# Two layer borders of a four-layer graph network: centring x earlier, reordering copies and transposes, Relu on another engine

**Trace summary.** One profiled execution on the slowest core, in us unless ns is written; L12 is line 12 of the kernel. 1 busy time (PEld: TensorE's weight loads), 2 busy tenths in 40 slices (PEclk: granted clock), 3 DMA queues, 4 the chain that ended last, 5 costly groups with the idle time before them and its releaser, 6 DMA issues.

```text
span 972.2 us, 18079 instructions
## 1 busy us (share of the span) xinstructions
PE 893.5 (92%) x7000; PEld 333.3 (34%) x7000; DVE 712.9 (73%) x1190; ACT 556.9 (57%) x995; POOL 533.9 (55%) x660
## 2 busy tenths in 40 slices
PE   6899999999999999999999799999979887899981
PEld 6733222222222222222222532333333335555650
DVE  4655557887878877887878678411559778999986
ACT  2689657666656656666656487100130165788853
POOL 3367659889898888988887010000000034688841
PEclk9679999999999999999999879999969866999986
DMA  8671211121212102111000000000000000000000
GB/s 171 155 133 38 56 59 40 31 69 36 74 33 69 37 23 75 41 60 42 27 14 23 2 1 1 1 2 1 1 1 1 1 0 0 1 1 1 1 1 22
DMA packets 23036, 32.65 MB, mean 34 GB/s; under 512 B 14587, under 2 KB 14715, under 8 KB 21926
## 3 DMA queue, kind: packets, MB, share of 16 engines
q1 hardware_dynamic: 20646, 23.11, 8.4%
q0 software_dynamic: 2304, 8.39, 4.7%
HBM read 38.58 MB, written 1.29 MB: 41 GB/s over the span
## 4 chain that ended last, share of the span: by engine, by line
PE 74%; DVE 17%; issue 4%; ACT 3%; DMA 0%; POOL 0%; DVEq 0%; ACTq 0%
PE ps L1486 23%; PE ps L1496 11%; PE ps L1670 9%; PE ps L1473 6%; DVE big L499 5%; PE ps L1465 4%; PE ps L1618 3%; PE ps L1739 2%; PE ps L1728 2%; PE ps L1342 2%; DVE big L932 2%; DVE big L496 2%; PE ps L1453 1%; DVE big L637 1%; PE ps L1749 1%
## 5 line engine op out<-in xcount | busy, mean ns | idle before, releaser
L637 DVE COPY_PREDICATED big<-mask,ps 128x512 f32<-128x512 uint8 x512 | 341.7, 729 | 113.9 <-PE ps L1473 109.4
L447 POOL TENSOR_SCALAR big<-big 128x512 f32<-128x512 f32 x512 | 356.7, 713 | 77.0 <-PE ps L1496 74.8
L1124 ACT ACTIVATE ps<-ps 128x512 f32<-128x512 f32 x512 | 268.8, 583 | 146.3 <-PE ps L1465 146.0
L1486 PE MATMUL ps<-big 128*32 128x512 f32 x2048 | 254.7, 602 | 0.0
L473 POOL TENSOR_TENSOR big<-big 128x512 f32<-128x512 f32 x34 | 56.3, 1657 | 262.3 <-ACT big L1269 262.3
L1496 PE MATMUL ps<-big 128*32 128x512 f32 x1024 | 135.4, 601 | 0.0
L1465 PE MATMUL ps<-op_r,op_l 18*128 18x512 bf16 x512 | 112.5, 385 | 5.5 <-DVE big L637 3.8
L1486 PEld LDWEIGHTS ps<-big 128*32 128x32 f32 x2048 | 53.7, 109 | 120.1 <-issue 109.8
L1473 PE MATMUL ps<-op_r,op_l 9*128 9x512 bf16 x512 | 74.9, 389 | 0.8 <-ACT ps L1124 0.5
L1728 PE MATMUL ps<-big 66*128 66x512 f32 (+3 forms) x160 | 73.5, 595 | 2.1 <-DVE big L496 2.1
L1473 PEld LDWEIGHTS ps<-op_r,op_l 9*128 9x128 bf16 x512 | 18.2, 91 | 154.5 <-ACT ps L1124 108.8
(11 more groups left out here) (308 smaller groups left out, 1109.2 us busy)
## 6 DMA issues: line engine op xcount, KB each, us to landing
big<-max_scratch SPq DMA_DIRECT2D x8, 1024.0 KB, 4.9
big<-rden_scratch SPq DMA_DIRECT2D x30, 256.0 KB, 3.3
big<-in_adj_dram POOLq DMA_DIRECT2D x12, 512.0 KB, 9.7
op_l<-split_scratch SPq DMA_DIRECT2D x56, 36.0 KB
op_r<-split_scratch SPq DMA_DIRECT2D x56, 36.0 KB
work<-in_adj_dram POOLq DMA_DIRECT2D x2, 512.0 KB, 13.5
h_nat<-in_adj_dram POOLq DMA_DIRECT2D x2, 512.0 KB, 11.9
x_nat<-in_x_dram SPq DMA_DIRECT2D x1, 512.0 KB, 4.8
```

The lines of the kernel that those rows point to most:

```text
L447: pool.tensor_scalar(ring[:, k % RING, :], vrow[:, head % 2, i0:i0 + HALF], HUGE, g0[:, head, jt:jt + 1], ALU.min, ALU.max).then_inc(s["ba ...
L637: dve.copy_predicated(ring[:, k % RING, :], mask[:, jt, i0:i0 + HALF], ps[:, slot("tile", k), :])\
L1124: act.activation(ps[:, at_slot, :], ps[:, at_slot, :], ACT.Relu, scale=-1.0).then_inc(s["relus"], 1)
L1486: m = pe.matmul(ps[32 * w:32 * (w + 1), MAIN, :], vp[:, head, jt + w // 2, 32 * (w % 2):32 * (w % 2 + 1)], ring[:, (u + w // 2) % RING, :] ...
```

**Starting point.**

- median of 3 runs: 975.49 us (974.43 to 976.28)
- profiled execution: 974.21 us, span 972.2 us
- TensorE busy: 893.5 us, 92%
- VectorE busy: 712.9 us, 73%
- ScalarE busy: 556.9 us, 57%
- GpSimd busy: 533.9 us, 55%
- mean granted TensorE clock: 0.927

**Task.**

```python
# layer 1
h = h - h.mean(-1); h = h / norm(h)
a = adj * softmax((h @ w_k) @ (h @ w_q).T / sqrt(8)); a = a / a.sum(-1)
x = x + (a + a@a/2 + (a@a)@(a@a)/6) @ h
# layer 2, on h = relu(layernorm(x))
Wh = h @ W
e = leaky_relu((Wh @ a1)[:, None] + (Wh @ a2)[None, :])
x = x + elu(softmax(where(adj > 0, e, -9e15)) @ Wh)
# layer 3, on h = relu(layernorm(x)): hyperbolic messages
logs = logmap(h_j, h_i) for every pair      # needs all pair distances
x = x + expmap(sum_j(adj * logs), h)
```

**Patch.** In layer 1 the mean is taken from x after the second application, into a place of its own (`x_cent`): what the last application adds has rows of mean zero, so `work = Y/6 + x_cent` is already centred. The last addition to x itself is made once for all blocks behind the loop. Squares and the last Y go to places in op_l and op_r. The variance goes to the root without a copy of its own. ScalarE copies the third quarter of hT ahead of its last root, and TensorE takes that quarter's products ahead of `row_scores(1)` and `turn_h(3)`.

In layer 2 to 3, `turn_out(0)` stands behind step 0 of the second half rather than behind step 2, `turn_left(0)` ahead of step 6 rather than behind it, and `turn_left(1)` at k = 5 rather than 4. ScalarE makes the Relu of both halves, and the second half's scaled copy (`rden`), which VectorE made.

```diff
-        Y = [y[:, :, :], h[:, :, 0:D], y[:, :, :], h[:, :, 0:D]]
+        kq_home = [v[:, b, :].bitcast(F32).rearrange("p (t d) -> p t d", t=NT) for v in (op_l, op_r) for b in range(2)]
+        Y = [y[:, :, :], h[:, :, 0:D], y[:, :, :], kq_home[0]]
+        x_cent, y_sq = kq_home[1], kq_home[2]
...
+                if n == 1:
+                    link(dve.reduce_sum(stat[:, 0, :], x[:, :, :], AX.X))
+                    link(dve.scalar_tensor_tensor(x_cent, bc(stat[:, 0, :]), -1.0 / D, x[:, :, :], ALU.mult, ALU.add))
             for c in range(BLOCKS):
...
-                link(dve.scalar_tensor_tensor(x[:, of, :], Y[APPS - 1][:, of, :], 1.0 / 6.0, x[:, of, :], ALU.mult, ALU.add))
-                layer_norm_of(of, "hc_ready")
+                link(dve.scalar_tensor_tensor(work[:, of, :], Y[APPS - 1][:, of, :], 1.0 / 6.0, x_cent[:, of, :], ALU.mult, ALU.add))
+                link(tt(y_sq[:, of, :], work[:, of, :], work[:, of, :], ALU.mult))
+                link(dve.reduce_sum(stat[:, 1, of], y_sq[:, of, :], AX.X))
+                ts(stat[:, 4, of], stat[:, 1, of], 1.0 / D, LN_EPS, ALU.mult, ALU.add).then_inc(s["ln_var"], 1)
+                root_of_four(stat[:, 2, of], stat[:, 4, of], of)
+                dve.scalar_tensor_tensor(h[:, of, 0:D], work[:, of, :], 0.0,
+                                         stat[:, 2, of].unsqueeze(2).to_broadcast([P, TB, D]), ALU.max, ALU.mult)\
+                    .then_inc(s["hc_ready"], 1)
+            link(dve.scalar_tensor_tensor(x[:, :, :], Y[APPS - 1], 1.0 / 6.0, x[:, :, :], ALU.mult, ALU.add))
...
-                dve.wait_ge(s["part_in"], 3 * b + 2)
-                ts(h[:, of, 0:D], work[:, of, :], 0.0, None, ALU.max).then_inc(s["part_in"], 1)
...
-            def scaled_part(b):
-                dve.wait_ge(s["g_read_b"], 2 * b + 1)
-                ts(rden[0:DX, b * TW:(b + 1) * TW], lhs3[0:DX, b * TW:(b + 1) * TW], minus2, None, ALU.mult).then_inc(s["g_read"], 1)
+            def scaled_part():
+                dve.wait_ge(s["g_read_b"], 1)
+                ts(rden[0:DX, 0:TW], lhs3[0:DX, 0:TW], minus2, None, ALU.mult).then_inc(s["g_read"], 1)
...
-                elif k == 6:
-                    scaled_part(1)
...
                 if c >= 2:
                     hT_out(c - 2)
+                if c == 3:
+                    hT_out(2)
                 root(3 + c, slice(c * TB, (c + 1) * TB))
             act.preload_act_table_set("natural_log_exp_and_others")
-            hT_out(2)
             hT_out(3)
...
+                act.activation(h[:, of, 0:D], work[:, of, :], ACT.Relu).then_inc(s["relus"], 1)
                 act.activation(elu[:, of, :], work[:, of, :], ACT.Square).then_inc(s["part_out"], 1)
...
+                if b == 1:
+                    act.activation(rden[0:DX, TW:2 * TW], ps[0:DX, 6:8, :].rearrange("p b n -> p (b n)"), ACT.Copy, scale=minus2)\
+                        .then_inc(s["g_read"], 1)
...
             row_scores(0)
+            values2(2)
             row_scores(1)
             turn_h(3)
-            values2(2)
             values2(3)
...
                 if b == 1:
-                    pe.wait_ge(s["g_read_b"], 3)
+                    pe.wait_ge(s["g_read"], 2)
...
+                    if b == 1 and jp == NT // 2 - 2:
+                        turn_left(0)
                     pe.wait_ge(s["gated"], b * NT + 2 * jp + 2)
...
-                    if b == 1 and jp == 2:
+                    if b == 1 and jp == 0:
                         turn_out(0)
                     if b == 1 and jp == NT // 2 - 2:
-                        turn_left(0)
                         turn_right(0)
...
-                elif k == 4:
+                elif k == 5:
                     turn_left(1)
```

More of the change, by code:

```diff
@@ L525, in sum_squares @@
                 link(dve.reduce_sum(dst, scratch, AX.X))
[L527 to L539, removed]
             def layer_norm(signal=None):
@@ L846, in activate @@
                     .then_inc(s["part_in"], 1)
-                dve.wait_ge(s["part_in"], 3 * b + 1)
+                dve.wait_ge(s["part_in"], 2 * b + 1)
                 link(dve.scalar_tensor_tensor(x[:, of, :], work[:, of, :], 0.0, x[:, of, :], ALU.max, ALU.add))
@@ L904, in _ @@
                         .then_inc(s["gated"], 1)
-            scaled_part(0)
+            scaled_part()
             top2 = (1.0 - 1e-5) ** 2
@@ L1217, in exp_part @@
             def exp_part(b):
-                act.wait_ge(s["part_in"], 3 * b + 1)
+                act.wait_ge(s["part_in"], 2 * b + 1)
                 act.activation(elu[:, rows_of(b), :], work[:, rows_of(b), :], ACT.Exp).then_inc(s["part_out"], 1)
@@ L1224, in squares_part @@
                 of = rows_of(b)
-                act.wait_ge(s["part_in"], 3 * b + 2)
+                act.wait_ge(s["part_in"], 2 * b + 2)
+                act.activation(h[:, of, 0:D], work[:, of, :], ACT.Relu).then_inc(s["relus"], 1)
                 act.activation(elu[:, of, :], work[:, of, :], ACT.Square).then_inc(s["part_out"], 1)
-                act.wait_ge(s["part_in"], 3 * b + 3)
+                act.wait_ge(s["relus"], TILES0 + BLOCKS + b + 1)
                 act.activation(relu2[:, of, :], h[:, of, 0:D], ACT.Square).then_inc(s["part_out"], 1)
```

**After the run.** Run time went down by 1.5%.

The changed kernel takes 960.28 us (median of 4 runs, 959.38 to 961.26) against 974.96 us (973.07 to 976.28) for the kernel before it: ratio 0.9851, interval 0.983 to 0.9872. Timed again later, unedited, it took 964.12 us (958.6 to 964.83) against 973.98 us: ratio 0.9883, interval 0.9853 to 0.9913.

What follows compares the result with a forecast made beforehand. The kernel was taken to be bound by a chain of hand-overs where the change acts, and after about 827 us by VectorE. Terms of 3.0, 4.5 and 4.0 us sum to 11.5 us: 975.5 - 11.5 = 964.0 us, range 959.5 to 969.0.

Steps and rivals of the forecast that it cites:

- Layer 1 to 2: First of three terms: shorter VectorE path behind the last sums, third quarter's copy and products sooner; 3.0 us saved.
- Layer 2 to 3: Second of three terms: first half's sums turned two steps sooner, so most of the wait there goes; 4.5 us saved.
- Layer 3, second half: Third of three terms: next distances come ahead of the left turn, VectorE loses the 1.53 us Relu; 4.0 us saved.
- The far side: ScalarE's added copy and new gaps keep TensorE at half clock some five more layer-3 tiles, about 977.5 us; slower 0.04.

**Why the prediction was right, and where its terms were off.**

The forecast was 964.0 us, 11.5 us less than before, in a range of 959.5 to 969.0. The measured 960.28 us lies in it, and so does the 964.12 us of the later timing. The main cause is the one forecast: waits that TensorE's fixed order put into the hand-overs between the engines are gone. In the traces (eight profiles, of the two kernels and of variants with one part put back), from the last sums of layer 1 to the end, the kernel went from 264.9 us to 254.0 and, in a second profile, 254.6 us, 10.3 to 10.9 us less. The largest part, 4.3 us where it acts, is the first half's output turn (`turn_out(0)`) placed two steps sooner. With that turn alone put back the kernel took 967.04 us against 964.12 us, VectorE again stood 4.58 us and TensorE 2.90 us, and from the last sums to the end the trace was 2.7 us longer (257.3 against 254.6 us), the same in a second profile. The intervals of the timed runs overlap, so this rests on the traces. Put back one at a time, the output turn, the second half's left turn and the border of layer 1 to 2 lengthen the trace from the last sums on by 2.7, 3.2 and 2.5 us; the 1.8 us that are left of 10.3 us match what the work moved to ScalarE and the first half's left turn brought (1.35 and 0.48 us, below). The sum came close in part by luck: the first term was 1.1 to 2.0 us too large and the second 1.1 us too small.

- **Layer 1 to 2, forecast 3.0 us, measured 1.0 to 1.9 us net.** The mechanism held: VectorE's chain for the last block is shorter, the third quarter's copy runs ahead of the table load, and TensorE's wait for the last quarter fell from 2.42 us to 0.41 and 0.19 us. The stretch shrank by 3.1 us in one profile and by 2.0 us in the other, in which the last eight products took 1.97 instead of 1.30 us, at the low clock. What the term left out came right behind it: the first half of layer 2 took 1.0 to 1.3 us more, since TensorE stayed at the low clock further into it (32 products in 6.20 and 5.92 us, before in 4.92 us, at full clock 3.62 us). With the whole border put back, the timed runs (963.15 us) could not tell it from the changed kernel; the trace from the sums on was 2.5 us longer.
- **Layer 2 to 3, forecast 4.5 us, measured 5.6 us** (33.93 to 28.3 us from the first copy of half-sums to the first distances). 4.26 us of it are the output turn. The other 1.35 us are the left turn placed ahead of TensorE's wait for a gated tile and the Relu off VectorE: no run put back either alone, but in the traces the gated tile comes 0.47 us sooner without the 0.43 us Relu, and the distances follow it 0.88 us sooner.
- **Layer 3, second half, forecast 4.0 us, measured 3.6 us** (48.98 to 45.4 us). With the left turn (`turn_left(1)`) alone put back a step, 3.13 us of it went in the trace, TensorE stood 7.81 us in it and VectorE 3.26 us for the distances behind it; the timed runs (964.76 us) could not tell that kernel from the changed one (964.12 us). The Relu and the scaled copy, which moved to ScalarE, are worth 0.48 us there (48.98 us before, 48.50 us with the left turn alone put back), not the 1.53 us that the Relu alone took on VectorE before: VectorE's next tile starts 1.33 us sooner without it, but an operation behind it then falls beside a GpSimd operation and takes 1.31 instead of 0.68 us.
- **The far side, not seen.** The prediction gave about 977.5 us if TensorE were held at half clock for five more tiles of layer 3. At the start of layer 3 it was held there for 30.7 us in both profiles of the changed kernel, against 34.1 us before. From the copy of the second half's right turn on, all eight profiles take 144.0 to 144.4 us: the rest of layer 3 moved as a block, as the prediction assumed.
- **Outside the change.** The first comparison's 14.7 us is more than the 10.3 to 10.9 us that the changed code shows. In the profiled execution 3.7 us of it lie ahead of the changed code's reach, and in a second profile of the same kernel they are gone (707.7 us up to the last sums, against 703.6 us). Two stretches of layer 0 bear on them: the granted clock there (20 to 40 and 340 to 360 us) was 0.74 and 1.00 in the one execution, 0.55 and 0.91 in the other, and behind them the two executions stand 1.8 and 3.5 us apart. The later timing of the same kernel gave 9.9 us. So the sum of 11.5 us was nearer to what the change does than the first result suggests.

The Trainium skill, page "TensorE: Matmul & The Clock Gate", section "What's actually happening", says that the number of products which run before the clock rises differs from run to run of one kernel. The traces agree in kind: the part up to layer 1's last sums took 703.6 to 709.6 us in eight profiles, and the granted clock differed between two executions of one kernel as given above.

**What to carry to other kernels.**

In an in-order engine's program, place a transpose or a turn where its inputs are already there and its reader is nearly waiting, and never with ready work behind it that another engine needs: here two such moves by one or two steps brought 4.3 and 3.1 us where they act, of which 2.7 us of the first were left at the end. Cut two traces at the same instructions before crediting a change with the difference of two medians; here nearly 4 us of it belonged to code that nobody had touched. A part of 1 to 2 us can't be read from three rounds of a kernel whose runs differ by 6 us, but it can from the stretch between two instructions, as far as the same code keeps its time there: from the first gated tile to the first copy of half-sums the same code took 22.20 and 23.86 us in two profiles.

**What the runs showed of the hardware that was not expected.**

- In this kernel the clock took back some of what a shorter wait brought. Placing the output turn sooner saved 4.26 us in its stage, and 1.24 us were lost behind the first distances, where the same three groups of TensorE ran 10.71 instead of 8.82 us; the loss in the stretch was the same in each repeat.
- With the output turn moved alone, in the kernel before, the clock fell right behind the turn (16 products in 3.09 us instead of 1.92), which it did not in the changed kernel: the same edit was worth 2.6 us in that stage instead of 4.3 us (one profile).
- The Relu on VectorE took 1.53 us in layer 3 while GpSimd worked, and 0.43 us in layer 2 where GpSimd stood; on ScalarE it took 0.61 us in layer 3 beside GpSimd. The Trainium skill, page "SBUF — State Buffer", section "Who interferes with whom", says that VectorE's fastest modes and GpSimd exclude each other from a shared port pair and that ScalarE has ports of its own; the three durations agree with it, and no run here took GpSimd away.
